# VectorE's dependent pairs stand apart, in a new table of letters, in a four-layer transformer kernel

## The chip, the cores and the metric

One Trainium2 chip, and one of its cores. The metric is the device time of one execution in microseconds (us); the kernel before took 370.75, 370.86 and 371.41 us in its three runs, a median of 370.86 us. A profile is one such execution, recorded instruction by instruction.

## The reference, cut to what matters

Two sequences of 512 tokens with 128 features each go through four layers in a row. The first three are transformer layers with 16 heads of 8 features, each with its own way of conditioning; the fourth has two MLPs and no attention. All is float32.

```
x: (2, 512, 128)
for each of three layers:
    h = layernorm(x) * scale1 + shift1            # shift, scale, gate from a vector of conditions
    q, k, v = h @ Wq, h @ Wk, h @ Wv              # 16 heads of 8; layers 2 and 3 turn q and k (rotary)
    x = x + gate1 * (softmax(q k^T * c) v) @ Wo
    h = layernorm(x) * scale2 + shift2
    x = x + gate2 * gelu(h @ W1 + b1) @ W2        # 512 hidden features
fourth layer:
    n = where(mask, layernorm(x) * s + t, 0)
    x = x + gate * where(mask, mlp_a(n) + mlp_b(n), 0)     # 128 hidden features each
    x = x + gate' * mlp_c(layernorm(x) * s' + t')          # 256 hidden features
```

The softmax is a true one: each row of 512 scores has its own maximum taken off before the exponential. There are 3 layers x 2 sequences x 16 heads x 512 rows of scores.

## The kernel before, in words

**Tiles.** A sequence is four tiles of 128 tokens. One layer of one sequence is a chain; attention goes by half of its queries (two tiles), a half job, and there are 12. A half job has 32 tiles of maxima (MAX: 128 queries against 512 keys of one head) and 32 of exponentials (EXP: the same scores again, turned, 256 queries against two times 128 keys of one head). Eight maxima make a group; there are 48 groups, numbered through the program.

**The path of a group.** TensorE writes a score tile into one of three PSUM banks (max_ps, L662), and VectorE reduces it to one maximum for each query (L1151). When all eight of a group are there, item SPLIT makes two bf16 parts of their negatives: the upper part (L1141), then, from it, the rest (L1142). Item ROWS turns both into rows: a transpose on TensorE (L834), a copy on ScalarE (L986), and a DMA into spare rows of q_stack. The scores for EXP (L671) then come out with the maximum already off; ScalarE takes the exponential out of one of four PSUM banks (exp_ps, L974), and TensorE multiplies with the values (item PV, L849).

**The dense part of a chain.** OG, OT and WO bring the attention's result to the residual stream x, four W1 chunks (ScalarE's gelu, L950) and W2 are the MLP. WO and W2 end in an addition on VectorE (L1117; L1114 in the masked MLP). Item SX then takes the statistics of the new x: `bn_stats` for each tile (L1005) and `bn_aggr` for each tile (L1008); GpSimd makes the inverse deviation (L1170, L1171), and XH normalises, on VectorE (L1072) and GpSimd (L1244).

**What sets the order.** Every engine walks the same list, ORDER, and issues its own share of each item in that order; semaphores hold an engine until what it needs is there. ORDER comes from ORDER_TEXT, a table of letters written out: m and n are the two streams of MAX, E is EXP, S is SPLIT, R is ROWS, P is PV, and a to q are the dense items of one chain and half or quarter, each letter meaning the next one of its stream.

**Waits on VectorE's own work.** VectorE waits on a semaphore wherever an instruction reads what an earlier one of its own wrote. The kernel before does so at once in three places: between the two instructions of SPLIT and between `bn_stats` and `bn_aggr` (both by `settle`, which counts the first one on a semaphore and waits for it), and after every addition of WO, W2 and W2S, where VectorE waits until its own addition is done (L1119, L1120). SPLIT itself waits for the last maximum of each of the two streams of its group (L1137, L1138), and the first maxima of a group wait for SPLIT of two groups before (L1148, L1149), since mx has room for two.

Of the kernel before, what the change touches and what calls it, by code (L numbers as in the profile page):

```python
# [126 lines left out]
def job_items(k, h):  # L127
# [7 lines left out]
    names = ["OT", "WO", "SX", "XH", "TR"] + mlp("W1") + ["SX", "XH", "TR"]  # L135
    if k < CHAINS:
        names += ["K", "Q", "RK", "RQ", "SQ"]
    else:
        names += ["MK"] + mlp("W1S") + ["SX", "XH", "TR"] + mlp("W1F")
# [13 lines left out]
def streams():  # L153
# [6 lines left out]
        "S": [("SPLIT", G, 0, 0) for G in range(2 * CHAINS * GROUPS)], "R": [("ROWS", G, 0, 0) for G in range(2 * CHAINS * GROUPS)],  # L160
# [110 lines left out]

# [1148 lines left out]
```

## Time and profile before

| | |
|---|---|
| runs | 370.75, 370.86, 371.41 us (median 370.86) |
| the profiled execution, first to last instruction | 369.9 us |
| VectorE busy | 323.8 us (88%) |
| ScalarE busy | 315.3 us (85%) |
| TensorE busy, as modelled | 359.4 us (97%) |
| GpSimd busy | 186.8 us (51%) |
| VectorE's maxima, L1151 | 384, 240.9 us busy |
| TensorE's clock | full from 25 us on |

The profiled execution's own time is known as its span, 369.9 us, which is 0.96 us less than the median of the runs; what lies around the span (the start of the program and its end) is taken as these 0.96 us. Busy time counts each engine by itself, and two instructions that overlap on an engine are counted once. TensorE's ends are modelled, so its 97% is not a measure of how full it is; its waits are.

### The profile page before, as it was taken

The numbers are of one execution on the slowest core, as the hardware profiler recorded it, in microseconds if no ns is written. First come the engines' busy times: TensorE is split into PE (matmuls) and PEld (weight loads), VectorE is DVE, ScalarE is ACT, GpSimd is POOL, SyncE is SP. The second block draws the span as 40 slices with busy tenths as digits, with TensorE's granted clock in tenths as the row PEclk, the third lists the DMA queues.
The fourth block names the chain that finished last, engine by engine and source line by source line (L and its number), as shares of the span: only waits on it lengthen the run. The fifth ranks groups of instructions, "written<-read, shape, count | busy, mean of one in ns | idle before, by whom it ended". The sixth has DMA issues, their size and how long they took to land.

```text
span 369.9 us, 10416 instructions
## 1 busy us (share of the span) xinstructions
PE 359.4 (97%) x3703; PEld 204.8 (55%) x3704; DVE 323.8 (88%) x769; ACT 315.3 (85%) x632; POOL 186.8 (51%) x290
## 2 busy tenths in 40 slices
PE   8999999999999999999999999999999999999996
PEld 3635444446655555655457555565554564557875
DVE  6389999999999799898999999998999999973672
ACT  6304888999999899889999899999899999998874
POOL 5385899953595143771034792216780102023873
PEclk9989999999999999999999999999999999999999
DMA  7810427310015000014000033000041000000001
GB/s 244 224 41 18 119 82 193 102 45 17 6 31 144 3 2 6 2 45 132 4 0 3 3 90 86 4 2 7 1 133 43 2 4 4 2 4 2 1 3 57
DMA packets 17187, 17.64 MB, mean 48 GB/s; under 512 B 2460, under 2 KB 15454, under 8 KB 17120
## 3 DMA queue, kind: packets, MB, share of 16 engines
q1 hardware_dynamic: 15840, 16.19, 15.7%
q10 hardware_dynamic: 1296, 0.79, 0.9%
q8 instruction: 30, 0.49, 0.6%
q14 instruction: 21, 0.17, 0.2%
HBM read 6.62 MB, written 0.52 MB: 19 GB/s over the span
## 4 chain that ended last, share of the span: by engine, by line
PE 43%; POOL 3%; ACT 2%; issue 1%; DVE 1%; POOLq 0%; ACTq 0%
PE pv_ps L849 14%; PE max_ps L662 7%; PE exp_ps L671 7%; PE max_ps L795 4%; PE exp_ps L782 4%; PE exp_ps L717 1%; PE exp_ps L631 1%; POOL rstd L1171 1%; PE max_ps L631 1%; ACT probs L974 1%; PE exp_ps L834 1%; PE max_ps L652 1%; PE max_ps L753 1%; ACT hid L950 1%; PE exp_ps L760 0%
## 5 line engine op out<-in xcount | busy, mean ns | idle before, releaser
L1151 DVE TENSOR_REDUCE mx<-max_ps 128x1 f32<-128x512 f32 x384 | 240.9, 681 | 7.8 <-PE max_ps L662 6.3
L974 ACT ACTIVATE probs<-exp_ps 128x512 f32<-128x512 f32 x384 | 200.2, 604 | 15.9 <-PE exp_ps L671 14.6
L662 PE MATMUL max_ps<-k_stack,q_stack 64*128 64x512 bf16 x384 | 111.3, 384 | 2.6 <-issue 2.0
L849 PE MATMUL pv_ps<-probs,v_ones 128*32 128x256 f32 x1536 | 103.2, 385 | 0.1
L671 PE MATMUL exp_ps<-q_stack,k_stack 64*128 64x256 bf16 x768 | 98.4, 272 | 1.1 <-DMA q_stack<-mrows 1.1
L1170 POOL TENSOR_SCALAR var_eps<-mv 128x2 f32<-128x2 f32 (+2 forms) x33 | 6.4, 193 | 138.2 <-DVE mv L1008 137.2
L849 PEld LDWEIGHTS pv_ps<-probs,v_ones 128*32 128x32 f32 x1536 | 43.0, 109 | 31.9 <-issue 8.8
L671 PEld LDWEIGHTS exp_ps<-q_stack,k_stack 64*128 64x128 bf16 x768 | 41.9, 94 | 29.5 <-ACT probs L974 13.3
L662 PEld LDWEIGHTS max_ps<-k_stack,q_stack 64*128 64x128 bf16 x384 | 31.9, 93 | 46.2 <-DVE mx L1151 27.2
L782 PE MATMUL exp_ps<-hT,w 128*128 128x256 f32 x96 | 26.7, 397 | 0.1
L1171 POOL TENSOR_TENSOR rstd<-var_eps,half 128x2 f32<-128x2 f32 (+2 forms) x33 | 23.5, 713 | 2.7
L986 ACT ACTIVATE mrows<-exp_ps 8x256 bf16<-8x256 bf16 x48 | 17.2, 360 | 7.5 <-PE exp_ps L834 7.4
L950 ACT ACTIVATE hid<-exp_ps,vec 128x256 f32<-128x256 f32 x48 | 20.1, 475 | 1.6 <-PE exp_ps L782 1.2
L795 PE MATMUL max_ps<-wg,hid 128*128 128x128 f32 x160 | 21.1, 283 | 0.0
L795 PEld LDWEIGHTS max_ps<-wg,hid 128*128 128x128 f32 x160 | 19.0, 191 | 1.9 <-issue 1.7
L1244 POOL TENSOR_SCALAR xhat<-x,mv,rstd 128x128 f32<-128x128 f32 x22 | 18.3, 831 | 2.2
L782 PEld LDWEIGHTS exp_ps<-hT,w 128*128 128x128 f32 x96 | 16.1, 189 | 5.7 <-issue 2.0
L1289 POOL TENSOR_TENSOR work<-work,rot 128x256 f32<-128x256 f32 x16 | 11.4, 728 | 12.3 <-ACT work L921 12.1
L1005 DVE BATCH_NORM_STATS2 bst<-x 128x6 f32<-128x128 f32 x64 | 15.5, 282 | 0.6
L908 ACT ACTIVATE hT<-exp_ps,modv 128x256 f32<-128x256 f32 (+1 forms) x22 | 13.0, 595 | 2.1 <-PE exp_ps L717 2.0
L950 ACT ACT_TABLE_LOAD x11 | 14.1, 1283 | 0.7 <-PE exp_ps L782 0.6
L1117 DVE TENSOR_TENSOR x<-max_ps,xg 128x256 f32<-128x256 f32 (+1 forms) x21 | 8.6, 407 | 7.0 <-PE max_ps L795 6.7
(129 smaller groups left out, 480.9 us busy)
## 6 DMA issues: line engine op xcount, KB each, us to landing
k_stack<-parts SPq DMA_DIRECT2D x36, 128.0 KB, 2.7
q_stack<-parts SPq DMA_DIRECT2D x30, 128.0 KB
w<-in_w_dram SPq DMA_DIRECT2D x4, 448.0 KB, 3.7
w<-in_w_dram SPq DMA_DIRECT2D x4, 256.0 KB, 2.9
w<-in_ada_dram SPq DMA_DIRECT2D x1, 896.0 KB, 5.0
w<-in_rows_dram SPq DMA_DIRECT2D x1, 832.0 KB, 6.8
q_stack<-mrows SPq DMA_DIRECT2D x48, 4.0 KB
x<-in_x_dram SPq DMA_DIRECT2D x2, 256.0 KB, 3.4
```

What stands on the lines that cost most here:

```text
L662: return pe.matmul(max_bank(n), half(q_stack, b, pair, j)[:, t * P:(t + 1) * P], half(k_stack, b, pair, j), start=True, stop=True)
L671: return pe.matmul(exp_bank(e)[:, of_two * HALF:(of_two + 1) * HALF], half(k_stack, b, pair, j)[:, kt * P:(kt + 1) * P], half(q_stack, b, ...
L782: pe.matmul(exp_bank(n)[:, 0:len(tiles) * P], w1[:, c * P:(c + 1) * P], h_of(name, k, h)[:, cols], start=True, stop=True).then_inc(exp_ful ...
L795: mm = pe.matmul(max_bank(n)[:, tt * D:(tt + 1) * D], hid(k, j)[:, t * P:(t + 1) * P], w2[:, j * D:(j + 1) * D], start=(j == 0), stop=(j = ...
L849: mm = pe.matmul(pv_ps[32 * j:32 * j + 32, cols_of(g // 2)], v_ones[:, b, kt, 4 * g + j, :], probs[:, (4 * i + j) % RING_P, cols_of(of_two ...
L950: act.activation(hid(k, c)[:, cols], exp_bank(n)[:, 0:width], f, bias=bias).then_inc(exp_read, 1)
L974: act.activation(probs[:, tile % RING_P, :], exp_bank(e), ACT.Exp, scale=SCORE_SCALE[hc // 2 // NB]).then_inc(exp_read, 1)
L986: act.activation(mrows[:, G % 2, :], exp_bank(n)[0:8].bitcast(BF16)[:, 0:HALF], ACT.Copy).then_inc(exp_read, 1)
L1005: ins = dve.bn_stats(bst[:, b, t, :], x[:, b, t, :])
L1151: dve.tensor_reduce(mx[:, G % 2, 0, t, j, 1, pair % 2:pair % 2 + 1], max_bank(n), AX_X, ALU.max).then_inc(max_read, 1)
L1171: pool.tensor_tensor(rstd[:, slot, own], var_eps[:, slot, own], half[:, own], ALU.pow).then_inc(rstd_ready, 1)
L1244: pool.tensor_scalar(xhat(slot, t), x[:, b, t, :], mv[:, slot, t, 0:1], rstd[:, slot, t:t + 1], ALU.subtract, ALU.mult).then_inc(xhat_pool, 1)
```

## The change: three edits and a table

1. SPLIT becomes two items: SPLIT makes the upper part and counts it on `max_rounded`; a new item REST, letter T, waits for that count and makes the rest. SPLIT waits once, for the later of its group's last two maxima.
2. SX becomes two items: SX waits for the addition whose result it reads and takes `bn_stats`, counted on `stats_taken`; a new item AG waits for that count and takes `bn_aggr`. GpSimd's inverse deviation stands at AG now. The wait behind every addition is gone.
3. The first maxima of a group name their two waits in the other order.

ORDER_TEXT is another table, with 48 T and 31 more letters for the AG items. The count of every other item is as before.

```diff
-    names = ["OT", "WO", "SX", "XH", "TR"] + mlp("W1") + ["SX", "XH", "TR"]
+    names = ["OT", "WO", "SX", "AG", "XH", "TR"] + mlp("W1") + ["SX", "AG", "XH", "TR"]
...
-        "S": [("SPLIT", G, 0, 0) for G in range(2 * CHAINS * GROUPS)], "R": [("ROWS", G, 0, 0) for G in range(2 * CHAINS * GROUPS)],
+        "S": [("SPLIT", G, 0, 0) for G in range(2 * CHAINS * GROUPS)], "T": [("REST", G, 0, 0) for G in range(2 * CHAINS * GROUPS)],
+        "R": [("ROWS", G, 0, 0) for G in range(2 * CHAINS * GROUPS)],
...
-tmnnAmnmmnmSnmRnnmmntEEEEnrySyPmRmEEnEtmnmEEnEntSmEEnmRVmEEnmtEDnnEmSPmEEEnnRPEmDEnAExmnEmPSEmEEnnERPmEEmnEDnEtSPmEEnmDERrPnEEED
+tmnnAmnmmnmSnTmRnnmmntEEEESyrTynERmEtEmnmEPEnnEmtSDnmEEmVETnEmnRPmEEnmtSnTEmEEnPREmrnEmADEmnEESnPTEnnEtEmDRPEmEmEnDPmnEEEEmPSmED
...
-            def statistics(b, norm):
-
-                slot, tiles = SLOT[norm], tiles_of(norm[1])
-                for t in tiles:
+            def take_statistics(b, norm):
+
+                for t in tiles_of(norm[1]):
                     ins = dve.bn_stats(bst[:, b, t, :], x[:, b, t, :])
-                settle(ins)
-                for t in tiles:
-                    ins = dve.bn_aggr(mv[:, slot, t, :], bst[:, b, t, :])
+                return ins
+
+            def join_statistics(b, norm):
+
+                for t in tiles_of(norm[1]):
+                    ins = dve.bn_aggr(mv[:, SLOT[norm], t, :], bst[:, b, t, :])
                 ins.then_inc(stats_ready, 1)
...
                 elif name == "SX":
-                    statistics(b, item[1:])
+                    for hh in (h,) if h != WHOLE else (0, 1):
+                        dve.wait_ge(*read_by_dve((("WO", "W2", "W2S")[c], k, hh, 0)))
+                    take_statistics(b, item[1:]).then_inc(stats_taken, 1)
+                elif name == "AG":
+                    dve.wait_ge(stats_taken, TAKEN_NO[item[1:]] + 1)
+                    join_statistics(b, item[1:])
...
                     ins.then_inc(max_read, 1)
-                    if name != "W2F":
-                        dve.wait_ge(max_read, FULL[n])
...
-                    for j in range(HALVES):
-                        dve.wait_ge(*read_by_dve(("MAX", G // GROUPS, GROUP_BEATS * (G % GROUPS) + GROUP_BEATS - 1, j)))
+                    last = GROUP_BEATS * (G % GROUPS) + GROUP_BEATS - 1
+                    dve.wait_ge(max_read, max(FULL[MAX_USE["MAX", G // GROUPS, last, j]] for j in range(HALVES)))
                     if G >= 2:
                         dve.wait_ge(*read_by_act(("ROWS", G - 2, 0, 0)))
-                    settle(dve.tensor_reduce(upper[:, :, 2:4], mx[:, G % 2, 0, :, :, 1].rearrange("p t j a -> p (t j) a").unsqueeze(3), AX_X, ALU.max, negate=True))
+                    dve.tensor_reduce(upper[:, :, 2:4], mx[:, G % 2, 0, :, :, 1].rearrange("p t j a -> p (t j) a").unsqueeze(3), AX_X, ALU.max,
+                                      negate=True).then_inc(max_rounded, 1)
+                elif name == "REST":
+
+                    G = k
+                    dve.wait_ge(max_rounded, G + 1)
                     dve.tensor_reduce(mx[:, G % 2, 1, :, :, 0].rearrange("p t j a -> p (t j) a"), mx[:, G % 2, :, :, :, 1].rearrange("p both t j a -> p (t j) a both"),
                                       AX_X, ALU.add, negate=True).then_inc(max_split, 1)
...
+                    dve.wait_ge(max_full, FULL[n])
                     if G >= 2 and m % GROUP_BEATS == 0:
                         dve.wait_ge(max_split, G - 1)
-                    dve.wait_ge(max_full, FULL[n])
...
-                elif name == "SX":
+                elif name == "AG":
                     inv_std(item[1:], EPS[layer - 1] if c == 0 else EPS[layer])
```

**VectorE in the middle of the program.** In the rows of the program before, L1151 is a maximum, L1141 and L1142 are SPLIT's two instructions, L1117 is an addition, L1005 and L1008 are the statistics; in brackets stand the semaphores that the instruction waits for. These rows are groups 23 and 24 before:

```order
L1151 TENSOR_REDUCE mx<-max_ps 128x1 [waits max_full,max_split] x2
L1117 TENSOR_TENSOR x<-max_ps,xg 128x256 [waits xg_ready,max_full]
L1151 TENSOR_REDUCE mx<-max_ps 128x1 [waits max_full,max_read]
L1151 TENSOR_REDUCE mx<-max_ps 128x1 [waits max_full] x5
L1141 TENSOR_REDUCE mx<-mx 128x4x2 [waits exp_read,max_read]
L1142 TENSOR_REDUCE mx<-mx 128x4x2 [waits dve_step]
L1151 TENSOR_REDUCE mx<-max_ps 128x1 [waits max_full,max_split] x2
L1151 TENSOR_REDUCE mx<-max_ps 128x1 [waits max_full] x2
L1005 BN_STATS bst<-x 128x6 x2
L1008 BN_AGGR mv<-bst 128x2 [waits dve_step]
L1008 BN_AGGR mv<-bst 128x2
L1151 TENSOR_REDUCE mx<-max_ps 128x1 [waits max_full] x3
```

In the changed program the same stretch reads as follows; a maximum is L1168 there, SPLIT is L1153 and REST L1159, the addition is L1131, and SX and AG are L1010 and L1016:

```order
L1131 TENSOR_TENSOR x<-max_ps,xg 128x256 [waits xg_ready,max_full]
L1168 TENSOR_REDUCE mx<-max_ps 128x1 [waits max_full] x3
L1010 BN_STATS bst<-x 128x6 [waits max_read]
L1010 BN_STATS bst<-x 128x6
L1168 TENSOR_REDUCE mx<-max_ps 128x1 [waits max_full]
L1016 BN_AGGR mv<-bst 128x2 [waits stats_taken]
L1016 BN_AGGR mv<-bst 128x2
L1168 TENSOR_REDUCE mx<-max_ps 128x1 [waits max_full] x2
L1153 TENSOR_REDUCE mx<-mx 128x4x2 [waits exp_read,max_read]
L1168 TENSOR_REDUCE mx<-max_ps 128x1 [waits max_split,max_full] x2
L1159 TENSOR_REDUCE mx<-mx 128x4x2 [waits max_rounded]
L1168 TENSOR_REDUCE mx<-max_ps 128x1 [waits max_full] x3
```

The maximum behind the addition no longer waits for it, one maximum now stands between the two halves of the statistics, and two stand between the two halves of the group's split.

**TensorE at ROWS of group 24.** L834 is the transpose of ROWS, L662 the scores of a maximum, L671 those of an exponential, L849 the product with the values. Before:

```order
L662 MATMUL max_ps<-k_stack,q_stack 128x512 [waits max_read]
L671 MATMUL exp_ps<-q_stack,k_stack 128x256 [waits exp_read,rows_in_stack1]
L671 MATMUL exp_ps<-q_stack,k_stack 128x256
L662 MATMUL max_ps<-k_stack,q_stack 128x512 [waits max_read]
L671 MATMUL exp_ps<-q_stack,k_stack 128x256 [waits exp_read]
L671 MATMUL exp_ps<-q_stack,k_stack 128x256
L834 MATMUL exp_ps<-ident_bf,mx 8x128 [waits exp_read,max_split]
L834 MATMUL exp_ps<-ident_bf,mx 8x128
L849 MATMUL pv_ps<-probs,v_ones 32x256 [waits exp_read]
```

In the changed program, where the transpose is L840, the scores are L668 and L677 and the product is L855:

```order
L677 MATMUL exp_ps<-q_stack,k_stack 128x256 [waits exp_read,rows_in_stack1]
L677 MATMUL exp_ps<-q_stack,k_stack 128x256
L668 MATMUL max_ps<-k_stack,q_stack 128x512 [waits max_read]
L677 MATMUL exp_ps<-q_stack,k_stack 128x256 [waits exp_read]
L677 MATMUL exp_ps<-q_stack,k_stack 128x256
L855 MATMUL pv_ps<-probs,v_ones 32x256 [waits exp_read]
L855 MATMUL pv_ps<-probs,v_ones 32x256 x7
L668 MATMUL max_ps<-k_stack,q_stack 128x512 [waits max_read] x2
L677 MATMUL exp_ps<-q_stack,k_stack 128x256 [waits exp_read]
L840 MATMUL exp_ps<-ident_bf,mx 8x128 [waits exp_read,max_split]
```

ROWS has moved behind a product with the values and two more maxima. Over the whole list, the counts that the prediction uses were made in the order of VectorE's items: how many stand between the first of a pair and the second.

## Rows read from the trace of the kernel before

**Rows 1.** The page: the span, and each engine's busy time.
```profile
span 369.9 us, 10416 instructions
PE 359.4 (97%) x3703; PEld 204.8 (55%) x3704; DVE 323.8 (88%) x769; ACT 315.3 (85%) x632; POOL 186.8 (51%) x290
```

**Rows 2.** Busy us by stretch: PE, PEld, DVE, ACT, POOL; clock, DMA share, GB/s.
```profile
25.00:75.00 50.00, 48.32 (x514) 22.78 (x510) 48.78 (x103) 38.01 (x79) 42.80 (x47) 1.00 0.35 95
75.00:125.00 50.00, 48.66 (x511) 28.20 (x506) 46.66 (x109) 46.75 (x91) 27.89 (x45) 1.00 0.16 45
125.00:175.00 50.00, 49.09 (x543) 27.42 (x542) 45.94 (x105) 45.33 (x91) 23.17 (x38) 1.00 0.13 35
175.00:225.00 50.00, 49.88 (x546) 28.06 (x548) 47.92 (x110) 46.44 (x92) 25.58 (x42) 1.00 0.10 27
225.00:275.00 50.00, 49.32 (x538) 27.71 (x538) 46.74 (x106) 46.34 (x93) 22.26 (x38) 1.00 0.09 25
275.00:325.00 50.00, 49.88 (x590) 26.69 (x590) 48.14 (x107) 48.76 (x100) 6.72 (x12) 1.00 0.07 20
325.00:370.00 45.00, 40.62 (x358) 31.85 (x355) 24.55 (x88) 34.18 (x79) 24.32 (x48) 1.00 0.05 13
```

**Rows 3.** Waits: engine and line, for whom; us in total, times, longest.
```profile
PEld max_ps L662 <- DVE mx L1151: 27.2, 75, 0.8
ACT probs L974 <- PE exp_ps L671: 14.6, 30, 2.6
...
DVE x L1117 <- PE max_ps L795: 8.5, 10, 3.0
...
ACT mrows L986 <- PE exp_ps L834: 7.4, 5, 4.0
DVE mx L1151 <- PE max_ps L662: 6.3, 17, 1.2
...
PEld exp_ps L834 <- DVE mx L1142: 5.3, 16, 0.8
```

**Rows 4.** VectorE in order of time: start us, us, instruction (xcount: several in a row).
```profile
178.94 1.28 DVE L1151 TENSOR_REDUCE mx<-max_ps 128x1 f32<-128x512 f32 x2
180.31 0.17 DVE L1141 TENSOR_REDUCE mx<-mx 128x8 bf16<-128x8 f32 x1
180.52 0.17 DVE L1142 TENSOR_REDUCE mx<-mx 128x8 f32<-128x16 f32 x1
180.61 2.48 DVE L1151 TENSOR_REDUCE mx<-max_ps 128x1 f32<-128x512 f32 x4
183.00 0.47 DVE L1005 BATCH_NORM_STATS2 bst<-x 128x6 f32<-128x128 f32 x2
183.51 0.25 DVE L1008 BATCH_NORM_AGGREGATE mv<-bst 128x2 f32<-128x6 f32 x2
183.68 1.85 DVE L1151 TENSOR_REDUCE mx<-max_ps 128x1 f32<-128x512 f32 x3
...
185.70 3.07 DVE L1151 TENSOR_REDUCE mx<-max_ps 128x1 f32<-128x512 f32 x5
188.69 0.16 DVE L1141 TENSOR_REDUCE mx<-mx 128x8 bf16<-128x8 f32 x1
```

**Rows 5.** VectorE in order of time, another group.
```profile
109.51 3.14 DVE L1151 TENSOR_REDUCE mx<-max_ps 128x1 f32<-128x512 f32 x5 [0.17 <-PE max_ps L662]
112.69 0.17 DVE L1141 TENSOR_REDUCE mx<-mx 128x8 bf16<-128x8 f32 x1
```

**Rows 6.** VectorE in order of time: last maxima, an addition, and the program's last addition.
```profile
324.90 3.29 DVE L1151 TENSOR_REDUCE mx<-max_ps 128x1 f32<-128x512 f32 x5
328.11 0.41 DVE L1117 TENSOR_TENSOR x<-max_ps,x 128x256 f32<-128x256 f32 x1
328.56 0.17 DVE L1141 TENSOR_REDUCE mx<-mx 128x8 bf16<-128x8 f32 x1
...
366.92 0.74 DVE L1117 TENSOR_TENSOR x<-max_ps,xg 128x256 f32<-128x256 f32 x2 [0.76 <-PE max_ps L795]
```

**Rows 7.** GpSimd in order of time, behind the statistics at 183 us.
```profile
184.13 0.73 POOL L1171 TENSOR_TENSOR rstd<-var_eps,half 128x2 f32<-128x2 f32 x1
```

More of the change, by code:

```diff
@@ L138, in job_items @@
     else:
[L139 removed]
+        names += ["MK"] + mlp("W1S") + ["SX", "AG", "XH", "TR"] + mlp("W1F")
     return with_counts(names, k, h)
@@ new lines @@
+EnbmaSaEnFEPmnbabbbsSTnmbaTRbEmbnmPbPnmaaanEmSEZTbaREmEnRbbbbEnEDEEamPnEmEEnPmEEnbEEnPSETnEDEmFmPREmEDnPDmOEEDESnEGEnPTcmEmEEcDR
+ccPnEnEmcEVEmnEEmcSPnnEEmcTcnmccnmSRTcmnEEPcREnEmEnPmESEnEEPcEmETnEmPRcnEmEPOnEEmcGEEmncdnmEEdEdESdETnmEdPPRnnEEEmdcccdmndSddmnd
+TEEdEmdnEPRmmEdPEcSnTEmEndPREZmEnndddDdmEEmEnDESTPEmEmnEEPREnnEmPDdEDDOmnDESVnEmEEmTPnEEEGEnEmPSTReEmnEReEmnEEEnPemEenEEmPESnEFE
+mETPmnEERnEPemmEEEnPnEmEESnPTOmEnEeGPREmmnfeemneffSeEfnTmEfeEmnEfPenmSTfefffEmnEeffefRmEmfneeeEEEmPREnEmnSETfPmEnEfemEEnfZffREmE
@@ new lines @@
+nnSEEePnEmnDEEETPmDEnEEmPRDEnnfEDEmPOmEEESmEnPEmTEGmDDEnERPngSEETEmmnVgnERmgEEnPEgnEEmEPgSmTEEnmEPRgnmEEEnPnEEmmESPnEEmTEnPmOngG
+ggZnmSRhmgThEhhEEEnmhgnEggmEPEEnEgEmPRmFnghEEnmgSggmnhhTmnhhnEmEhghShEEmnRPEmEEhEnTPhgEmnnSEhhThEmRRhEnmEEmDEPmnEEEnPmEEmEnESPDh
+ETDmDEEmnPOEEnEnDEGDEnRSPTiEEmnEmPRnEEEinmEEEmPiEnEmiEESTPEnEmiPREnmEnEiPEmnEEEnPSETnmEmERPOmnEiGinmiimSEnETimEREnnEEniVjiEnEmmS
+ETPEEniEmEPnEimimERPmniimnSEEPTnEmnPREmEEmnSEPTEmnEnEEPREmEnmEPmOEEnESTEGEnPREEFEmEnPnEEmEmPEEmnkSTjjjEEPREEkEEPEkEEEijEEPEkkEij
@@ L184 @@
+PPjiOjijjkGjlqkjkjlqkqkqlilqlkkqjilqqqklljljlqllkljjqkqqkljlqklqkjlqlqjqljlliqqqkkkjliqjjlkjqklqqkklqkl
 """
@@ L269, in number_items @@
     return numbers
+TAKEN_NO = {item[1:]: n for item, n in number_items("SX").items()}
 NORM_NO = {item[1:]: n for item, n in number_items("ST", "SX").items()}
@@ L343, in check_plan @@
                 assert here < at[("XH",) + key], (name, k, h)
+        if name == "AG":
+            assert at["SX", k, h, c] < here
+            assert all(here < p for (m, *norm), p in at.items() if m == "SX" and p > at["SX", k, h, c])
         if name == "XH":
-            assert at["SX" if k >= NB else "ST", k, h, c] < here
+            assert at["AG" if k >= NB else "ST", k, h, c] < here
             for key in two_later((k, h, c)):
@@ L1062, in dense @@
                     dve.wait_ge(x_in[k], 16)
-                    statistics(b, item[1:])
+                    settle(take_statistics(b, item[1:]))
+                    join_statistics(b, item[1:])
                 elif name == "SX":
-                    statistics(b, item[1:])
+                    for hh in (h,) if h != WHOLE else (0, 1):
[3 more added lines that the diff above has]
+                    dve.wait_ge(stats_taken, TAKEN_NO[item[1:]] + 1)
+                    join_statistics(b, item[1:])
                 elif name == "XH":
```

14 lines of the change are left out of this document (3 added, 11 removed).

## The prediction

> **What bounds the kernel now.** I read the page first. VectorE is busy 88% of the span and ScalarE 85%; TensorE's 97% has modelled ends, so I set it aside until the waits [rows 1]. Then the busy time by stretch: the reader is to see that VectorE works 46 to 49 of every 50 us from 25 to 325 us, and only 24.6 of 45 behind that [rows 2]. ScalarE stands beside it: VectorE is the fuller of the two in four of the six stretches (48.78 against 38.01 in the first), ScalarE by a hair in the second (46.75 against 46.66) and clearly in the sixth (48.76 against 48.14). Then the waits: TensorE waited 75 times, 27.2 us in all, for a maximum to free its bank, and VectorE only 17 times, 6.3 us, for scores [rows 3]. So up to the last maximum, which ends at 328.19 us (324.90 + 3.29) [rows 6], VectorE sets the pace, with ScalarE close behind. The 41.7 us from there to the end of the span are a chain of latencies in the dense layer, in which VectorE is half idle.
>
> Last, VectorE in order of time, for how one instruction follows another. Two maxima in a row take 1.28 us and five 3.07 [rows 4]: (3.07 - 1.28) / 3 = 0.60 from one start to the next, and 1.28 - 0.60 = 0.68 for one alone. So an instruction that waits for nothing new starts 0.08 us before the one ahead ends. One that waits for the instruction just ahead starts 0.04 us after its end: L1142 at 180.52 behind 180.31 + 0.17, L1008 at 183.51 behind 183.00 + 0.47 [rows 4], L1141 at 328.56 behind the addition's 328.11 + 0.41 [rows 6]. So a dependent pair in a row costs 0.08 + 0.04 = 0.12 us of VectorE. SPLIT behind its group's last maximum costs 0.12 too where that was the first stream's (112.69 behind 109.51 + 3.14 [rows 5]; nine times), and 0.17 where it was the second's (180.31 behind 178.94 + 1.28 is 0.09 [rows 4]; six times). Where another maximum stands between, SPLIT overlaps like any other: 188.69, before 185.70 + 3.07 [rows 4].
>
> **The change part by part.** No instruction is added or removed on any engine that computes; ScalarE's table loads are 25 in both orders. What changes is the number of dependent neighbours. Counted in the order, up to the last maximum, at 0.12 us each:
> - SPLIT and REST: 47 pairs, all neighbours before; 19 still are, 28 have one to six items between. -28 x 0.12 = -3.36 us.
> - The wait behind an addition: 18 times before; 6 statistics still stand right behind theirs. -12 x 0.12 = -1.44.
> - `bn_stats` and `bn_aggr`: 18 pairs before, 6 still neighbours. -12 x 0.12 = -1.44.
> - SPLIT right behind its last maximum: 15 before, 19 now, +4 x 0.12 = +0.48. The single wait should cost 0.12 in all of them: the six at 0.17 give 6 x 0.05 = -0.30.
> - One first maximum now stands right behind the REST that it waits for (before, four items at least lay between): +0.12.
> The sum is -5.94 us of VectorE before 328.19. OG's pair, `settle` in place as before, stays.
>
> Behind the last maximum the same pairs lie in a stretch that waits for TensorE and GpSimd, 0.76 us ahead of the last addition alone [rows 6]. I cost them at nothing: GpSimd's work there is the same, in nearly the same order. SPLIT of the last group now stands ahead of an addition that it stood behind (328.56 for 328.23), but its rows go to ScalarE, which has exponentials queued; from -0.4 to +0.4 us, I take 0.
>
> Three things get later by the parting. First, `bn_aggr`, and with it GpSimd's inverse deviation: that is done 1.35 us after `bn_aggr` starts (184.13 + 0.73 - 183.51 [rows 4, 7]). In the order at least two maxima stand between AG and XH, 0.17 + 2 x 0.60 = 1.37 us, so it is just covered; ten of the 18 have only these two, and if each missed by a maximum's 0.12 the cost were 1.2 us. I take 0. Second, REST, and with it ROWS on TensorE (a rival below). Third, the swapped waits: they matter only where VectorE waits for scores, 17 times at most [rows 3], 17 x 0.05 = 0.85 us either way; I take 0. The new table also moves every other wait. VectorE's waits for products and scores are 8.5 and 6.3 us [rows 3]; I found the distances in the order much as before (last W1 chunk to W2: 37 items summed over nine places, in both), except OT to WO, 47 items for 60. Bounds from the rows: all 6.3 us of waits for scores gone, or come once more, -6.3 and +6.3 us; a list made anew moves such waits about, so I take 0.
>
> What part of the 5.94 us reaches the end? Where VectorE is the fuller, all of it: TensorE's 27.2 us of waits for banks shrink with it. Where ScalarE is, nothing. Four stretches of six: 5.94 x 4 / 6 = 3.96 us. The span falls from 369.9 to 365.9, and the 0.96 us between span and median make it 366.9 us.
>
> The Trainium skill speaks against the change: "VectorE: DVE Perf Modes", section "The DRAIN you can't avoid", tells of eight copies that took the same time with a semaphore after each as with one after the last, and advises to count operations, not semaphores. By it the sum would be 0 and the time 370.9. The trace here disagrees: a start 0.04 us behind the end with the wait, 0.08 ahead of it without [rows 4].
>
> **The rivals.**
> - *All of it comes through, and some waits with it.* For: ScalarE's own 14.6 us of waits for scores [rows 3] sit behind TensorE's waits for VectorE, so it need not hold the pace anywhere. 370.86 - 5.94 = 364.9, and down to 363.5 if a fifth of the 6.3 us goes too.
> - *No change.* The 0.12 us are there, but a shorter VectorE only waits more for scores: ScalarE, 46 to 49 us busy in each 50 from 75 us on [rows 2], holds the four banks of exponentials, TensorE stands in front of them in its queue, and the next scores come no earlier. Or a wait for the instruction just ahead delays nothing and the 0.12 us belong to the kinds of instructions. 370.9. Against the second: SPLIT itself starts early or late by what stands ahead of it. The skill's rule above would make it this one.
> - *Slower: ROWS waits for REST.* TensorE takes its queue in order, and REST now ends up to 0.60 us later in 28 groups. ROWS already waited for the split 16 times, 5.3 us, and ScalarE five times behind it, 7.4 us [rows 3]. With three banks TensorE can be at ROWS too early only where at most two uses of a bank stand between the split's end and ROWS: 13 groups before, 18 now. At the old 0.33 us a wait that is 1.7 us more on TensorE, which the scores waiting in banks, up to 2 x 0.60 us for VectorE, hide. If instead a third of the 28 (16 of 48 waited) are later by 0.60 us on the path, that is 28 / 3 x 0.60 = 5.6 us against the 3.96: 372.5. It decides from seven groups on (3.96 / 0.60).
>
> **How the numbers follow.** The forecast, most of the parted time comes through: 0.50, 366.9, itself from 365 to 369. All and more: 0.20, 363.5 to 365. No change: 0.13. Slower: 0.17, 371.6 to 373.2 (366.9 + 6.3, the upper bound of the moved waits). Within 0.2% (0.74 us, about what a measurement of this kernel can tell) of 370.86 is 370.1 to 371.6. Faster is the first two, 0.70; the same 0.13; slower 0.17. The range goes from 364.0 to 371.9, with some 0.05 below (360.6, the lower bound, lies far outside: ScalarE would have to follow all of it) and 0.15 above; the likeliest case alone is 365 to 369.
>
> **What would show each step.** In the changed profile: (1) 769 instructions on VectorE again, a maximum every 0.60 us; REST behind a maximum starting 0.08 us before its end, and 0.04 us after SPLIT's where they are neighbours. (2) VectorE's busy share between 25 us and the last maximum goes up, and the last maximum ends near 324.2 instead of 328.19. (3) TensorE's wait for maxima below 27.2 us. (4) From the last maximum to the end still 41 to 42 us. (5) TensorE's wait for the split near 7 us, no longer single waits than 0.8 us. The prediction is wrong if the last maximum ends no earlier though the gaps are gone (then look at who VectorE waits for: scores, or products ahead of additions), if the stretch behind it grows, or if the gaps are still there.

## The result: 367.92 us for 370.86, about 3 us gained where 4 had been forecast

The changed kernel took 367.50, 367.76, 368.08 and 368.61 us, median 367.92. The kernel before, run beside it, took 370.75, 370.86, 371.41 and 376.05 us; against these the ratio is 0.9887 (95% interval 0.985 to 0.9924): faster, by 1.1%. The medians, 367.92 and the 370.86 of the first three, are 2.94 us apart, 0.8%. The forecast was 366.9 us, 3.96 us less than before, in a range of 364.0 to 371.9. Executions differ in how long TensorE's clock stands at the lower of its two levels, and at the same mean granted clock the gain is 2.9 to 3.5 us: 371.58 us (36 executions of the kernel before, run beside the experiments) for 368.61 (one of the changed kernel) at 0.995, 371.13 (4) for 367.63 (2) at 0.999, and 370.97 (10) for 368.08 (one) at 1.0.

The page of the changed kernel's profile, span and busy time:

```profile
span 365.7 us, 10402 instructions
PE 357.3 (98%) x3703; PEld 204.1 (56%) x3704; DVE 321.6 (88%) x769; ACT 314.4 (86%) x632; POOL 186.6 (51%) x290
```

The span fell by 4.2 us [rows 1]; 365.9 was forecast. The execution took 367.5 us by the clock of the runs, so 1.8 us lie around the span. Some 0.2 us of the fall is the clock's: from 18 to 22 us the profiled execution of the kernel before was granted 0.57 on average (1.2 GHz for most of it), the changed one 1.00. A later run (e8_guard), alike to the changed kernel up to there and granted 0.57 too, ends its 33rd maximum at 44.75 us where the changed kernel does at 44.53.

Busy time by stretch, columns as in [rows 2]:

```profile
25.00:75.00 50.00, 48.91 (x537) 23.51 (x537) 49.62 (x106) 39.54 (x83) 43.07 (x48) 1.00 0.37 100
75.00:125.00 50.00, 49.89 (x503) 28.54 (x495) 48.08 (x110) 47.66 (x92) 28.98 (x47) 1.00 0.15 40
125.00:175.00 50.00, 49.62 (x559) 27.73 (x558) 45.80 (x105) 45.11 (x93) 21.51 (x36) 1.00 0.13 35
175.00:225.00 50.00, 49.62 (x548) 28.15 (x545) 46.98 (x110) 46.76 (x93) 24.22 (x40) 1.00 0.13 34
225.00:275.00 50.00, 49.88 (x549) 27.66 (x551) 47.58 (x111) 46.34 (x93) 24.07 (x40) 1.00 0.12 34
275.00:325.00 50.00, 49.68 (x600) 26.88 (x593) 47.66 (x105) 49.44 (x101) 6.22 (x11) 1.00 0.01 3
```

VectorE got fuller in three stretches (48.78 to 49.62, 46.66 to 48.08, 46.74 to 47.58) and less full in the others, the last of which now ends behind its last maximum [rows 2]; there ScalarE is busy for 49.44 of 50 us.

The waits, as in [rows 3]:

```profile
PEld max_ps L668 <- DVE mx L1168: 27.4, 73, 0.8
ACT probs L980 <- PE exp_ps L677: 14.9, 34, 2.3
DVE x L1131 <- PE max_ps L801: 9.9, 11, 2.8
DVE mx L1168 <- PE max_ps L668: 5.8, 19, 0.6
ACT mrows L992 <- PE exp_ps L840: 5.8, 4, 4.5
PEld exp_ps L840 <- DVE mx L1159: 4.2, 11, 1.2
```

TensorE waits for maxima as long as before (27.4 for 27.2 us), and for the split less (4.2 for 5.3 us).

VectorE in order of time, in the stretch that the order showed (start, duration, instruction):

```profile
175.24 0.48 DVE L1010 BATCH_NORM_STATS2 bst<-x 128x6 f32<-128x128 f32 x2
175.63 0.67 DVE L1168 TENSOR_REDUCE mx<-max_ps 128x1 f32<-128x512 f32 x1
176.22 0.24 DVE L1016 BATCH_NORM_AGGREGATE mv<-bst 128x2 f32<-128x6 f32 x2
176.38 1.26 DVE L1168 TENSOR_REDUCE mx<-max_ps 128x1 f32<-128x512 f32 x2
177.67 0.17 DVE L1153 TENSOR_REDUCE mx<-mx 128x8 bf16<-128x8 f32 x1
177.75 1.29 DVE L1168 TENSOR_REDUCE mx<-max_ps 128x1 f32<-128x512 f32 x2
178.95 0.16 DVE L1159 TENSOR_REDUCE mx<-mx 128x8 f32<-128x16 f32 x1
```

The maximum behind SPLIT starts at 177.75, 0.09 us before SPLIT's end (177.67 + 0.17), and REST at 178.95, again 0.09 before the end of what stands ahead of it. In [rows 4] SPLIT's second half started 0.04 us after the first half's end. Only SPLIT itself still waits for its neighbour (177.67 for 176.38 + 1.26). Two other places hold the same two instructions as neighbours, once of one group and once of two:

```profile
91.19 0.16 DVE L1153 TENSOR_REDUCE mx<-mx 128x8 bf16<-128x8 f32 x1
91.26 0.16 DVE L1159 TENSOR_REDUCE mx<-mx 128x8 f32<-128x16 f32 x1
...
171.14 0.17 DVE L1153 TENSOR_REDUCE mx<-mx 128x8 bf16<-128x8 f32 x1
171.35 0.17 DVE L1159 TENSOR_REDUCE mx<-mx 128x8 f32<-128x16 f32 x1
```

At 171 us REST is that of the SPLIT ahead of it and starts 0.04 us after its end. At 91 us it is the group before's (this group's SPLIT and REST are parted), and it starts 0.09 us before the end. Both name the same semaphore; only the one whose count comes from its neighbour is held. So the stall belongs to the dependence, not to the kind of instruction.

The last maxima, and the program's last addition:

```profile
321.26 3.27 DVE L1168 TENSOR_REDUCE mx<-max_ps 128x1 f32<-128x512 f32 x5 [0.22 <-PE max_ps L668]
324.56 0.17 DVE L1153 TENSOR_REDUCE mx<-mx 128x8 bf16<-128x8 f32 x1
...
362.75 0.74 DVE L1131 TENSOR_TENSOR x<-max_ps,xg 128x256 f32<-128x256 f32 x2 [0.60 <-PE max_ps L801]
```

The last maximum ends at 324.53 us (328.19 before [rows 6]); the forecast had 324.2.

To see where the 3.67 us come from, I cut the time from VectorE's first maximum to its last at every instruction, in each run's profile. How much later an instruction starts than 0.083 us ahead of its neighbour's end is waiting: from 0.10 to 0.125 or 0.165 to 0.18 us, the sizes of a dependent pair, it counts as a neighbour's stall, all else (less what starts earlier still) as other. What is left is work. So first maximum + work + stalls + other = last maximum, and with the tail behind it that is the span:

| kernel | median us | ratio to before (95%) | work | stalls (count) | other | last maximum | tail | span |
|---|---|---|---|---|---|---|---|---|
| before | 370.86 | | 275.8 | 14.41 (119) | 16.6 | 328.2 | 41.7 | 369.9 |
| changed | 367.92 | 0.9887 (0.985 to 0.9924) | 277.2 | 8.82 (74) | 17.2 | 324.5 | 41.2 | 365.7 |
| e1_pairs_back | 383.81 | 1.0317 (1.0271 to 1.0363) | 276.5 | 13.04 (109) | 24.6 | 335.5 | 44.9 | 380.4 |
| e1b_vector_back | 371.82 | 0.9999 (0.9973 to 1.0026) | 275.8 | 12.86 (108) | 18.7 | 328.3 | 41.5 | 369.8 |
| e2_old_table | 371.55 | 0.9998 (0.9973 to 1.0024) | 276.2 | 12.83 (108) | 16.4 | 326.5 | 42.6 | 369.1 |
| e5_old_parted | 379.91 | 1.0211 (1.017 to 1.0252) | 275.9 | 6.69 (54) | 33.2 | 336.8 | 42.6 | 379.4 |
| e11_old_rest_parted | 376.05 | 1.0098 (1.0063 to 1.0132) | 277.0 | 8.88 (73) | 25.5 | 332.3 | 42.6 | 374.9 |
| e9_old_parted_rows | 379.14 | 1.0185 (1.0148 to 1.0222) | 275.8 | 6.86 (56) | 30.1 | 334.4 | 42.8 | 377.2 |
| e3_part_more | 371.94 | 1.0004 (0.9976 to 1.0033) | 276.5 | 5.92 (48) | 26.3 | 331.1 | 41.2 | 372.3 |
| e10_more_rows | 373.70 | 1.0044 (1.0018 to 1.007) | 276.4 | 5.76 (47) | 28.9 | 332.3 | 41.2 | 373.5 |
| e7_waits_10_11 | 370.48 | 0.9967 (0.994 to 0.9995) | 277.6 | 12.53 (105) | 15.5 | 326.7 | 41.0 | 367.7 |
| e8_guard | 368.04 | 0.9898 (0.9868 to 0.9928) | 276.1 | 8.86 (74) | 18.4 | 324.9 | 42.1 | 367.0 |
| e4_swap_back | 368.64 | 0.9902 (0.9865 to 0.9939) | 277.8 | 8.72 (73) | 17.7 | 325.5 | 41.2 | 366.7 |
| e12_few_more | 368.46 | 0.9891 (0.9855 to 0.9926) | 277.2 | 8.07 (67) | 17.3 | 323.7 | 42.1 | 365.8 |

The kernel before ran again beside each, so medians of different rows compare by their ratios. The columns from work on are of one profiled execution each, which took up to 2.2 us more (e3_part_more) or 1.6 us less (e1_pairs_back) than its kernel's median. Between before and changed the stalls fell by 5.59 us, but work grew by 1.46 and the other waits by 0.59; the first maximum came 0.13 us earlier, and the tail fell by 0.54.

Counting by size takes in other waits that happen to have such a size, and misses stalls of another size. Counted by the pairs themselves (an instruction right behind the one that it waits for), the stalls are 13.15 us in 109 places before, 7.16 in 61 in the changed kernel, 11.63 in 99 in e2_old_table, 7.16 in 61 in e11_old_rest_parted, and 13.8 to 14.1 in 113 in e1b_vector_back. From before to changed that is 5.99 us less, of which 3.67, or 61%, come through to the last maximum.

### The profile page after: what moved, and what is told of

Its sections match the earlier page's. It is cut to its first block, busy times and chain, and to the rows that moved or that the text cites. A ratio compares the mean times of both kernels' runs of the same rounds, so it can differ in the third digit from the quotient of the medians.

```text
span 365.7 us, 10402 instructions
## 1 busy us (share of the span) xinstructions
PE 357.3 (98%) x3703; PEld 204.1 (56%) x3704; DVE 321.6 (88%) x769; ACT 314.4 (86%) x632; POOL 186.6 (51%) x290
## 4 chain that ended last, share of the span: by engine, by line
PE 85%; DVE 8%; ACT 2%; issue 2%; POOL 1%; ACTq 1%; POOLq 0%; DVEq 0%
PE pv_ps L855 23%; PE max_ps L668 14%; PE exp_ps L677 13%; PE exp_ps L788 8%; PE max_ps L801 8%; DVE mx L1168 6%; PE exp_ps L637 4%; PE exp_ps L723 2%; PE max_ps L637 2%; PE pv_ps L647 2%; PE exp_ps L840 2%; PE max_ps L658 2%; PE exp_ps L658 1%; PE max_ps L759 1%; ACT probs L980 1%
## 5 line engine op out<-in xcount | busy, mean ns | idle before, releaser
L1168 DVE TENSOR_REDUCE mx<-max_ps 128x1 f32<-128x512 f32 x384 | 242.5, 682 | 7.0 <-PE max_ps L668 5.8
L668 PE MATMUL max_ps<-k_stack,q_stack 64*128 64x512 bf16 x384 | 107.9, 382 | 1.1 <-DMA k_stack<-parts 0.5
L855 PE MATMUL pv_ps<-probs,v_ones 128*32 128x256 f32 x1536 | 102.6, 385 | 0.0
L677 PE MATMUL exp_ps<-q_stack,k_stack 64*128 64x256 bf16 x768 | 97.3, 271 | 0.1
L855 PEld LDWEIGHTS pv_ps<-probs,v_ones 128*32 128x32 f32 x1536 | 41.7, 109 | 35.0 <-issue 11.0
L677 PEld LDWEIGHTS exp_ps<-q_stack,k_stack 64*128 64x128 bf16 x768 | 40.9, 94 | 29.7 <-ACT probs L980 10.8
L668 PEld LDWEIGHTS max_ps<-k_stack,q_stack 64*128 64x128 bf16 x384 | 31.0, 93 | 40.2 <-DVE mx L1168 27.4
L992 ACT ACTIVATE mrows<-exp_ps 8x256 bf16<-8x256 bf16 x48 | 17.2, 360 | 5.9 <-PE exp_ps L840 5.8
L1010 DVE BATCH_NORM_STATS2 bst<-x 128x6 f32<-128x128 f32 x64 | 15.5, 283 | 0.6
L1131 DVE TENSOR_TENSOR x<-max_ps,xg 128x256 f32<-128x256 f32 (+1 forms) x21 | 8.6, 408 | 6.9 <-PE max_ps L801 6.7
L956 ACT ACT_TABLE_LOAD x11 | 14.1, 1283 | 0.3 <-PE exp_ps L788 0.2
L1204 POOL TENSOR_TENSOR xg<-x,gate_b 128x256 f32<-128x256 f32 (+2 forms) x19 | 14.4, 763 | 0.0
```

Of the source, the lines that this page charges most:

```text
L668: return pe.matmul(max_bank(n), half(q_stack, b, pair, j)[:, t * P:(t + 1) * P], half(k_stack, b, pair, j), start=True, stop=True)
L677: return pe.matmul(exp_bank(e)[:, of_two * HALF:(of_two + 1) * HALF], half(k_stack, b, pair, j)[:, kt * P:(kt + 1) * P], half(q_stack, b, ...
L855: mm = pe.matmul(pv_ps[32 * j:32 * j + 32, cols_of(g // 2)], v_ones[:, b, kt, 4 * g + j, :], probs[:, (4 * i + j) % RING_P, cols_of(of_two ...
L956: act.activation(hid(k, c)[:, cols], exp_bank(n)[:, 0:width], f, bias=bias).then_inc(exp_read, 1)
L992: act.activation(mrows[:, G % 2, :], exp_bank(n)[0:8].bitcast(BF16)[:, 0:HALF], ACT.Copy).then_inc(exp_read, 1)
L1168: dve.tensor_reduce(mx[:, G % 2, 0, t, j, 1, pair % 2:pair % 2 + 1], max_bank(n), AX_X, ALU.max).then_inc(max_read, 1)
```

## The experiments

Two theories stood at the start. The prediction's: a parted pair gives VectorE 0.12 us, and most of that reaches the end. Its rival: the pairs' time is given back in waits, and what the kernel gains is due to the new list's order.

**The pairs put back in the new list, twice.** The first run has the new table, with the second halves and the waits back at their old places:

```diff
                     take_statistics(b, item[1:]).then_inc(stats_taken, 1)
-                elif name == "AG":
                     dve.wait_ge(stats_taken, TAKEN_NO[item[1:]] + 1)
...
                     ins.then_inc(max_read, 1)
+                    if name != "W2F":
+                        dve.wait_ge(max_read, FULL[n])
...
-                elif name == "REST":
-                    G = k
                     dve.wait_ge(max_rounded, G + 1)
...
-                elif name == "AG":
+                elif name == "SX":
                     inv_std(item[1:], EPS[layer - 1] if c == 0 else EPS[layer])
```

> The new table of letters with VectorE's own waits put back where they were: REST right behind SPLIT, bn_aggr right behind bn_stats, a wait behind every addition. Theory A (the parted pairs bring the gain): about 50 dependent neighbours of 0.12 us return before the last maximum, some 5.6 us of VectorE, of which the changed kernel's trace let 3.5 to 5.6 through: 371 to 373.5 us, and TensorE's waits for the split get fewer. Theory B (the new table brings it, by other waits): within 0.7 us of the changed kernel's 367.9.

It took 383.81 us, which neither theory allows. VectorE and TensorE show why (VectorE in order of time; then two waits):

```profile
86.00 1.29 DVE L1166 TENSOR_REDUCE mx<-max_ps 128x1 f32<-128x512 f32 x2 [6.60 <-PE max_ps L668]
...
PEld exp_ps L723 <- POOL xhat L1259: 7.6, 5, 5.3
...
PE exp_ps L723 <- POOL xhat L1259: 6.6, 3, 5.1
```

TensorE stands for GpSimd's normalised x, 5.3 us at once, and VectorE behind it without scores. The last line of the edit had put GpSimd's inverse deviation to SX, ahead of other work in GpSimd's own queue, and GpSimd waited there (in order of time; then busy time by stretch, columns as in [rows 2]):

```profile
73.59 0.19 POOL L1185 TENSOR_SCALAR var_eps<-mv 128x2 f32<-128x2 f32 x1 [7.31 <-DVE mv L1016]
...
82.23 0.81 POOL L1259 TENSOR_SCALAR xhat<-x,mv,rstd 128x128 f32<-128x128 f32 x1
...
75.00:82.00 7.00, 2.95 (x36) 1.44 (x31) 4.37 (x10) 3.94 (x8) 6.49 (x7) 1.00 0.07 28
82.00:89.00 7.00, 5.91 (x31) 2.93 (x31) 1.94 (x5) 3.02 (x5) 1.62 (x3) 0.51 0.06 14
```

GpSimd stands still for 7.31 us until the statistics are there, and the normalisation that TensorE needs comes behind the work so delayed, at 82.23 us (75.55 in the next run). TensorE, busy for 2.95 of the 7 us from 75 to 82, is then granted 0.51, its lower level of 1.2 GHz, from 82 to 89. So I ran the same without that line:

> As e1_pairs_back, but GpSimd's inverse deviation stays at AG, so only VectorE's waits are back. If e1's slowness was GpSimd's place (TensorE waited up to 5.3 us for GpSimd's half of XH there): 371 to 373.5 us, which is the parted pairs' worth in this table. If it was VectorE's waits themselves: 380 us or more.

371.82 us, ratio 0.9999: the whole gain is gone. The last maximum ends 3.79 us later, and the median is 3.90 us higher. Counted by pairs, 52 stalls came back, 6.7 to 6.9 us. That is more than the kernel before had: where the statistics stand right behind their addition, in eight places, two waits now stand one behind the other and take 0.19 us in place of 0.12, a size that the table leaves out:

```profile
94.54 0.41 DVE L1130 TENSOR_TENSOR x<-max_ps,xg 128x256 f32<-128x256 f32 x1
95.06 0.48 DVE L1010 BATCH_NORM_STATS2 bst<-x 128x6 f32<-128x128 f32 x2
```

The statistics start 0.11 us behind the addition's end here (94.54 + 0.41). In this list the parted pairs are worth the whole gain, and 55 to 57% of the time that putting them back adds comes through; VectorE's work fell by 1.4 us at the same time (XH, below), and the other waits, counted without the pairs, by 1.1 to 1.4. How the gain divides among the three kinds of pairs no run shows. By the rule of the Trainium skill that the prediction weighed ("VectorE: DVE Perf Modes", section "The DRAIN you can't avoid") putting semaphores back costs nothing; these two runs, 52 stalls and 3.9 us apart, disagree for dependent neighbours of 0.17 to 0.5 us.

**The edits in the old list.** ORDER_TEXT and the dense items are those of before, each SPLIT followed by its REST, each SX by its AG:

```diff
-    return order
+    after = {"SPLIT": "REST", "SX": "AG"}
+    return [one for item in order for one in ((item, (after[item[0]],) + item[1:]) if item[0] in after else (item,))]
```

> The edits with the old table of letters: REST stands right behind SPLIT and AG right behind SX, so only ten waits behind additions and the 0.05 us at six SPLITs go, 1.5 us of VectorE. Theory A (parted pairs): 369.4 to 370.9 us. Theory B in its other form (the edits gain by themselves, wherever the items stand): 368.

371.55 us, ratio 0.9998; the prediction's theory had wanted it below before, at 369.4 to 370.9. The stalls fell as counted (14.41 to 12.83 us) and the last maximum ends 1.73 us earlier, but the tail is 0.9 us longer and the medians show nothing. So the edits alone bring nothing that can be measured, the table without the parted pairs (e1b_vector_back) nothing, and both together some 3 us.

**The pairs parted in the old list.** Does any list gain by parting? A program moved each REST and AG of the old list that stood right behind what it waits for behind the next maximum, if it stays ahead of its consumer there: 38 REST and 18 AG.

```diff
-ORDER = make_order()
+ORDER, MOVED = parted(make_order())
```

> The edits with the old table, in which REST and AG alone are moved behind the next maximum where that is before ROWS and XH: 38 of 47 splits and all 18 statistics in VectorE's full stretch are parted, 32 dependent neighbours are left of those that the sum counted, 50 in the changed kernel. Groups in which at most two uses of a bank lie between the split's end and ROWS go from 13 to 29 (18 in the changed kernel). Theory A, with nothing else that counts: 8 us of VectorE less than before, 363 to 366 us, faster than the changed kernel. Rival (REST that ends late holds TensorE at ROWS, and with it the scores): 367.5 to 371.

379.91 us, slower than either theory had it (363 to 366, or 367.5 to 371). The stalls are at 6.69 us, the other waits at 33.2. In the waits:

```profile
DVE mx L1214 <- PE max_ps L714: 14.2, 35, 1.1
PEld exp_ps L886 <- DVE mx L1205: 13.1, 21, 1.2
...
DVE xhat L1132 <- POOL rstd L1234: 6.5, 10, 1.5
PE exp_ps L886 <- DVE mx L1205: 5.3, 11, 0.7
```

TensorE waits for REST at ROWS for 18.4 us (13.1 + 5.3) where it was 5.5 in both rows of the kernel before, 5.3 of them in [rows 3]; VectorE waits for scores 14.2 us where it was 6.3, and for GpSimd's inverse deviation at its own XH 6.5 us where it was 2.4. Two latenesses, then: REST's, and the statistics'. The next run leaves AG in place and moves the 38 REST alone (LEAST is how many uses of a bank, items that write into one of the three banks of max_ps, must remain ahead of the consumer):

```diff
-LEAST = {'SPLIT': 0, 'REST': 0, 'SX': 0, 'AG': 0}
+LEAST = {'SPLIT': 0, 'REST': 0, 'SX': 0, 'AG': 99}
```

> As e5_old_parted, with the 38 REST moved and the 18 AG left right behind SX. If REST's lateness alone made e5 slow: 377 to 380 us, with VectorE's waits for GpSimd's deviation back at 2.4 us. If the late bn_aggr did (6.5 us of waits for GpSimd in e5): 368 to 372 us.

```profile
PEld exp_ps L886 <- DVE mx L1205: 13.4, 21, 1.2
...
PE exp_ps L886 <- DVE mx L1205: 5.4, 11, 0.7
DVE work L1132 <- POOL rstd L1234: 4.2, 6, 1.8
DVE xhat L1132 <- POOL rstd L1234: 2.4, 2, 1.5
```

376.05 us, a little under what was expected. XH's wait is back at 2.4 us in 2 places, that at ROWS is not. So late REST costs 4.5 us against e2_old_table (376.05 - 371.55; 3.7 by the ratios), although 4.5 us of stalls went (11.63 to 7.16 by pairs), and the late `bn_aggr` another 3.9 (379.91 - 376.05). This is the prediction's slower rival, at work in the old list.

**ROWS put later too.** If the wait at ROWS is the whole cost, moving ROWS as far behind REST as it was should bring the gain. In e5_old_parted's list ROWS went behind the next use of a bank, 18 times in all, until as many uses (at most three) stand between REST and ROWS as in e2_old_table, as far as the exponentials that need the rows leave room:

```diff
 ORDER, MOVED = parted(make_order())
+ORDER, ROWS_MOVED = rows_later(ORDER, make_order())
```

> As e5_old_parted (old table, REST and AG moved behind the next maximum), and ROWS moved behind 18 further uses of a bank, so that as many of these, up to three, lie between the split's end and ROWS as in the old table: 16 close groups, 13 before, 29 in e5. If TensorE's waits at ROWS (18.4 us in e5, 5.5 before) are what made e5 slow: those fall below 9 us, VectorE's waits for scores fall with them, and the time to 366 to 370 us. If something else in e5 did it (the statistics parted, GpSimd's order): above 376 us still.

```profile
ACT mrows L1060 <- PE exp_ps L908: 10.2, 10, 4.5
...
PEld exp_ps L745 <- DMA q_stack<-mrows: 5.2, 8, 1.4
PEld exp_ps L908 <- DVE mx L1227: 4.8, 10, 1.2
```

379.14 us, and 366 to 370 had been expected: a miss. The wait for REST fell to 6.2 us (4.8, and 1.4 in PE's own rows), but TensorE now waits for the rows' DMA for 6.6 us (5.2, and 1.4 in PE's own rows; 2.8 in e5_old_parted) and ScalarE for the transposes for 10.2 (8.1 there). Part of the lateness moved one step on. The late statistics are in this run too (XH waits 6.6 us for GpSimd), so what ROWS put later brings with REST alone late is not shown.

**More pairs parted in the new list.** Nineteen split pairs are still neighbours there. The same program, on this list, moved 16 REST, 7 SPLIT and 6 AG:

```diff
-ORDER = make_order()
+ORDER, MOVED = parted(make_order())
```

> The changed kernel, with 16 more REST, 7 more SPLIT and 6 more AG moved behind the next maximum: 24 dependent neighbours left of 50, 26 groups close to ROWS in place of 18. Theory A: 26 x 0.12 = 3.1 us less of VectorE, of which two thirds or more come through: 364.8 to 366 us. Rival (ROWS waits for REST): 367.5 or more.

371.94 us, the whole gain lost, as the rival had it (the profiled execution was 2 us over its median, so its waits are read for their kind). They are those of the old list:

```profile
DVE mx L1213 <- PE max_ps L713: 10.0, 28, 1.4
...
PEld exp_ps L885 <- DVE mx L1204: 7.6, 14, 1.2
...
PE exp_ps L885 <- DVE mx L1204: 3.7, 6, 0.7
```

ROWS waits 11.3 us for 4.9 in the changed kernel, VectorE for scores 10.0 for 5.8. With ROWS behind 10 further uses of a bank, by the same line as in e9_old_parted_rows:

> As e3_part_more, and ROWS moved behind 10 further uses of a bank: 20 close groups, 26 in e3, 18 in the changed kernel. The same theory: waits at ROWS from 11.3 us in e3 to about 6, time 366 to 368.5 us; it beats the changed kernel if the rows still come in time for the exponentials. The other: 371 us or more.

373.70 us, not the 366 to 368.5 of the theory that ROWS' place is all: ROWS waits only 6.3 us, VectorE for scores 12.3.

**ScalarE's share.** The 4 / 6 of the prediction says that VectorE's time is free where ScalarE is the fuller. This run stops VectorE behind one maximum of each pair in the last two half jobs, where ScalarE is:

```diff
+                    if hc in (10, 11) and j == 0:
+                        dve.wait_ge(max_read, FULL[n])
```

> The changed kernel with a wait of VectorE for its own maximum behind each of the first stream's 32 maxima of the last two half jobs (276 to 325 us), where ScalarE is the fuller by the stretch's row (49.44 of 50 us, VectorE 47.66); two stand ahead of a SPLIT that waits anyway, so 30 x 0.12 = 3.5 us of VectorE. By the prediction's step (where ScalarE is the fuller, VectorE's time costs nothing until VectorE passes it): 0 to 1.8 us slower than the changed kernel. If VectorE sets the pace there too: 3 to 3.5 us slower, and the last maximum later by as much.

```profile
275.00:325.00 50.00, 49.21 (x574) 25.84 (x566) 47.38 (x100) 48.32 (x96) 6.24 (x11) 1.00 0.01 3
```

3.71 us of stalls were added, other waits fell by 1.72, the last maximum ends 2.19 us later, the median is 2.6 us higher. So some 60% comes through to the last maximum (2.19 / 3.71), between the all and the nothing of the two theories. ScalarE's own busy time there falls from 49.44 to 48.32: it follows the scores, so that its 49 of 50 us do not show that it sets the pace.

**XH held by GpSimd.** The work that grew by 1.46 us is XH on VectorE: its 22 instructions between the first maximum and the last take 9.49 us for 8.04. VectorE and GpSimd in order of time, at two of three places:

```profile
89.50 1.68 POOL L1208 TENSOR_TENSOR wg<-w,gate 128x128 f32<-128x128 f32 x2
90.14 1.13 DVE L1086 TENSOR_SCALAR xhat<-x,mv,rstd 128x128 f32<-128x128 f32 x1
...
133.87 0.83 DVE L1086 TENSOR_SCALAR xhat<-x,mv,rstd 128x128 f32<-128x128 f32 x1
133.87 0.75 POOL L1204 TENSOR_TENSOR xg<-x,gate_b 128x256 f32<-128x256 f32 x1
```

XH takes 0.34 us in most places. Here it ends 0.08 us after GpSimd's `tensor_tensor` does (90.14 + 1.13 and 133.87 + 0.83, against 89.50 + 1.68 and 133.87 + 0.75); the third place, at 302 us, reads alike. To test it, GpSimd's bias addition waits for VectorE's XH:

```diff
+                        pool.wait_ge(xhat_ready, SCALED[item[1:]])
```

> The changed kernel, in which GpSimd adds the gate's bias (L1204) only after VectorE's half of XH is done. In the changed kernel XH took 0.83 and 0.87 us in two places in which such an addition ran on GpSimd, 0.34 us alone. If the two engines hold each other up: XH back to 0.34 there, 1.0 us less of VectorE, 0 to 1 us less in time. If not: XH as long as now, and no change. A third place, beside the folding of a weight (L1208), is left as it is.

Work fell by 1.09 us as expected, 1.03 of it in XH: the two places with the bias addition are back at 0.34 us, and the one beside L1208, which the edit leaves alone, still takes 1.14. So the collision is the cause of XH's length. The time didn't fall: 368.04, ratio 0.9898. The other waits took 1.2 us back and the tail was 0.95 longer.

**The swapped waits, and a few pairs more.** In the first the two waits of a group's first maximum stand as before; the second has the guard of e8_guard, 7 SPLIT parted, and 4 REST, those that keep three uses of a bank ahead of ROWS.

```diff
-                    dve.wait_ge(max_full, FULL[n])
                     if G >= 2 and m % GROUP_BEATS == 0:
                         dve.wait_ge(max_split, G - 1)
+                    dve.wait_ge(max_full, FULL[n])
```

> The changed kernel with edit 3 undone: the first maxima of a group name their two waits in the old order. Predicted: no change (0 to 0.85 us either way), so 367.1 to 368.8 us. If the order of the two waits is worth something of its own: slower by more than 1 us.

```diff
+LEAST = {'SPLIT': 0, 'REST': 3, 'SX': 0, 'AG': 99}
...
-ORDER = make_order()
+ORDER, MOVED = parted(make_order())
...
+                        pool.wait_ge(xhat_ready, SCALED[item[1:]])
```

> The changed kernel with seven more SPLIT and four more REST behind the next maximum, only where three uses of a bank are left ahead of ROWS (18 close groups, as in the changed kernel), and with GpSimd's bias after VectorE's XH as in e8_guard: 8 dependent neighbours fewer, 0.9 us, and 1.1 us of XH. If it all comes through: 366 us, the fastest of all. If the list is so tight that any move costs a wait, as e3 and e10 say: 368 to 372 us.

368.64 and 368.46 us, ratios 0.9902 and 0.9891: both are the changed kernel's within the intervals. In e12_few_more the last maximum does end 0.85 us earlier, with 0.75 us of stalls less, and again the tail is longer (42.1 for 41.2). I found no version that beats the changed kernel.

## Why the prediction came out, step by step

- **The count times 0.12 us: held.** Measured: split pairs -3.29 (forecast -3.36), the wait behind additions -1.41 (-1.44), statistics -1.41 (-1.44), SPLIT behind its last maximum +0.12 (+0.18). Together that is -5.99 us, for -5.94 with the +0.12 for one REST ahead of a first maximum, which isn't seen. The table's -5.59 has 0.4 us of other waits of the same size in it. e1b_vector_back shows that the pairs are the cause.
- **The factor 4 / 6: near in size by luck, its reason not borne out.** It gave -3.96; the span fell by 4.2, 3.67 of it before the last maximum, and the medians are 2.94 apart. The step said that nothing comes through where ScalarE is the fuller, and all where VectorE is. The first half failed: in ScalarE's stretch e7_waits_10_11 brings some 60%. All is not seen either: over the whole program it is 61% from before to changed (3.67 / 5.99) and 55 to 57% in e1b_vector_back. Against the 5.99 us stand 1.46 of work and 1.0 of other waits; but e8_guard took most of that work away and got other waits in its place, so what holds the rest back stays open. That busy shares said which engine holds a stretch was the weak part: ScalarE's 49 of 50 us follows the scores that VectorE lets through.
- **XH: not foreseen, +1.45 us.** I had asked of XH only whether its inverse deviation comes late (that held: the wait is 2.6 us, twice, in the changed kernel). What GpSimd runs beside it I had not looked at. It costs no time that e8_guard could show.
- **The time around the span: mis-sized, and with it the 366.9.** I took the 0.96 us between one execution's span and the median of other executions; the changed execution's own are 1.8 us (367.5 - 365.7). That is most of the 1.0 us between forecast and median; the spans agree within 0.2, with some 0.2 us of the clock's in it.
- **ROWS waiting for the split near 7 us: missed.** It fell to 4.9 us in 12 waits (5.5 in 17 before, by the same view), though single ones reach 1.2 us. What parting adds was priced well: with the pairs back in the same list the wait is 2.9 us in 8 (e1b_vector_back), so parting adds 2.0 us, for 1.7 forecast. Missed was what the new list by itself takes off, 2.6 us (5.5 to 2.9): I counted the groups with little room (18 for 13) and not how far the list had put ROWS in the others. The row of the wait by its line in the changed kernel:

```profile
  DVE mx L1159: 4.9, 12
```

- **VectorE fuller up to the last maximum: in part.** Its six stretches hold 285.7 us for 284.2 [rows 2], and XH's longer times are 1.45 us of that; two inner ones are below before.
- **TensorE's wait for maxima below 27.2 us: missed,** 27.4. VectorE's gain shows in the earlier end, not there.
- **The tail of 41 to 42 us: held** (41.2), and the swapped waits at nothing too (e4_swap_back).
- **The rivals.** No change fell by the interval, and its reason by e1b_vector_back. The first rival's lower end is mis-added: a fifth of 6.3 us off 364.9 is 363.7, not 363.5. The slower one is real in the old list and about as dear as priced: in e11_old_rest_parted 4.5 us of loss and 4.5 us of stalls saved make 9 us for 38 REST, 0.24 us each (0.21 by the ratios), where the prediction's 5.6 us for 28 are 0.20 each. The new list escapes it; it has more room at ROWS (2.9 us of waits with the pairs back, for 5.5), but that this is the whole reason is not shown.

Open: why the tail differs from run to run of different lists (41.0 to 42.8 us, e1_pairs_back aside), and so why about 1 us of it stands against the earlier last maximum in e2_old_table, e8_guard and e12_few_more. No run takes it apart, and with one profile for each kernel it may lie in the execution rather than in the list. Open too: what keeps some 40% of the stalls' time from reaching the last maximum.

## What to carry to other kernels

Count the instructions that wait for the one right ahead of them on their engine, and price each from the trace: here 0.12 us, of which about 60% reached the last maximum. But parting a pair makes its second half later, so follow that result to its consumers on the other engines, all along the chain: where they were left in place, 0.1 us gained cost a wait of up to 1.2, and moving the first of them alone (e9_old_parted_rows, e10_more_rows) did not win the time back. To learn which part of such a change works, put the old waits into the new list as well as the edits into the old list: here each alone was worth nothing.

## What the runs showed of the hardware

An instruction of VectorE that waits for the one right ahead of it starts 0.04 us behind that one's profiled end, and the same instruction without such a dependence 0.09 us ahead of it (171.35 and 91.26 us above). Two such waits one behind the other made it 0.11 us behind (95.06 us in e1b_vector_back).

VectorE's normalisation in fp32, 128x128, SBUF to SBUF, 0.34 us alone, took 0.83, 0.86 and 1.13 us beside a `tensor_tensor` of GpSimd, and ended 0.07 to 0.09 us after it each time. That `tensor_tensor` was running already or started within 0.06 us of XH; one that started 0.12 us behind it (118.34 for 118.22 us in the changed kernel) left XH at 0.34. The Trainium skill, "SBUF — State Buffer", section "SBUF: two separate sides", says that the two engines share a pair of ports by an exclusive lock, which a VectorE instruction needs in a two-port mode or with two SBUF inputs, that the one which starts first has it for a whole instruction, and that the other blocks. The trace agrees that VectorE is held until GpSimd's end, though no run shows XH's mode. Held before it had begun, XH would end 0.34 us behind GpSimd, where the rows have 0.07 to 0.09; GpSimd's spans are rough in these profiles, so how much of XH had passed stays open.
